# A graph layer and eight experts: the gate of block 18, a run of filler matmuls, and the last expert's second product by tiles of slots

**Profiler page.** The page is one execution under the profiler, slowest core; times in us unless marked ns, Lnnn a source line. Parts: engine busy times, 40 slices in busy tenths (PEclk is TensorE's granted clock), DMA queues, the critical chain, the costliest instruction groups (busy, mean ns, idle before and its releaser), DMA issues.

```text
span 1017.2 us, 23539 instructions
## 1 busy us (share of the span) xinstructions
PE 888.4 (87%) x5312; PEld 773.2 (76%) x5312; DVE 587.8 (58%) x1725; ACT 220.4 (22%) x325; POOL 644.0 (63%) x687
## 2 busy tenths in 40 slices
PE   1498897998998989699899899999999979999994
PEld 1386686886867877677678788878877769999994
DVE  6744364554544554244466565557655633799996
ACT  4011111111111111101121111112111113567562
POOL 3577777777777777277777777777777760022133
PEclk9989899998997999989899999999999998999997
DMA  8434546444446444133534434434334332554640
GB/s 257 131 113 130 177 118 192 118 116 146 120 137 208 119 147 118 55 109 115 145 107 121 148 115 149 116 117 118 116 117 116 114 131 78 177 169 134 198 126 24
DMA packets 75578, 133.85 MB, mean 132 GB/s; under 512 B 19164, under 2 KB 50937, under 8 KB 75431
## 3 DMA queue, kind: packets, MB, share of 16 engines
q0 software_dynamic: 32320, 84.73, 28.4%
q1 hardware_dynamic: 35084, 40.89, 12.8%
q10 hardware_dynamic: 8027, 6.66, 2.1%
HBM read 113.10 MB, written 22.60 MB: 133 GB/s over the span
## 4 chain that ended last, share of the span: by engine, by line
PE 45%; POOL 25%; issue 13%; DMA 9%; DVE 4%; DVEq 1%; ACTq 1%; ACT 0%; SPq 0%; POOLq 0%
POOL ring L528 25%; PE bank L859 13%; PE bank L893 12%; DMA ring<-table,src_rows 8%; PE bank L1044 5%; PE bank L1045 4%; PE bank L1046 4%; PE bank L880 2%; PE bank L939 1%; DVE accum L1256 1%; DMA rows<-in_x 1%; ACTq L707 1%; PE bank L1068 1%; DVE rows L1166 1%; PE bank L882 1%
## 5 line engine op out<-in xcount | busy, mean ns | idle before, releaser
L528 POOL DMA_INDIRECT ring<-table,src_rows x608 | 578.2, 951 | 208.5 <-issue 195.7
L859 PEld LDWEIGHTS bank<-hot,ring 128*128 128x128 f32 x2432 | 352.5, 199 | 147.1 <-DMA ring<-table,src_rows 105.2
L859 PE MATMUL bank<-hot,ring 128*128 128x112 f32 x2432 | 391.4, 290 | 72.7 <-DMA ring<-table,src_rows 55.6
L1256 DVE TENSOR_TENSOR accum<-bank,accum 128x224 f32 x626 | 245.2, 392 | 350.9 <-PE bank L859 333.4
L893 PE MATMUL bank<-weights,accum 128*128 128x256 f32 x1280 | 382.2, 396 | 0.7 <-DVE accum L1256 0.7
L893 PEld LDWEIGHTS bank<-weights,accum 128*128 128x128 f32 x1280 | 209.7, 198 | 7.4 <-DVE accum L1256 0.9
L1252 DVE TENSOR_SCALAR hot<-key_iota,key 128x112 f32<-128x112 f32 x626 | 182.7, 294 | 0.0
L579 POOL DMA_INDIRECT out<-y_out,slot_info x32 | 36.2, 1131 | 137.9 <-DVE y_out L1460 130.9
L643 ACT ACTIVATE turned_rows<-bank 128x256 f32<-128x256 f32 x40 | 15.3, 383 | 412.0 <-PE bank L871 394.5
L661 ACT ACTIVATE accum<-empty_rows 128x2048 f32<-128x2048 f32 x37 | 70.8, 1913 | 87.0 <-PE bank L893 48.0
L1044 PE MATMUL bank<-slot_hi,w_hi 128*128 128x392 f32 x128 | 43.8, 342 | 1.3 <-DVE slot_lo L1466 1.3
(11 more groups left out here) (175 smaller groups left out, 665.4 us busy)
## 6 DMA issues: line engine op xcount, KB each, us to landing
until_experts<-table SPq DMA_DIRECT2D x1280, 1.0 KB
until_experts<-table ACTq DMA_DIRECT2D x1024, 1.0 KB
w_raw<-in_L_ffn_w SPq DMA_DIRECT2D x16, 1024.0 KB, 5.8
ring<-table,src_rows POOLq DMA_INDIRECT x608
dispatched<-empty_rows SPq DMA_DIRECT2D x16, 393.5 KB
weights<-in_L_gnn_W SPq DMA_DIRECT2D x4, 1024.0 KB, 7.5
slot_rows<-dispatched SPq DMA_DIRECT2D x8, 392.0 KB
slot_res<-dispatched SPq DMA_DIRECT2D x8, 392.0 KB
```

Source lines behind the costliest of these rows:

```text
L528: pool.indirect_dma_start(ring[:, q, :], None, table[l], bass.IndirectOffsetOnAxis(ap=src_rows[:, c:c + 1], axis=0),).then_inc(L[l]["slot" ...
L859: last = nc.tensor.matmul(chunk_sum[c % SUMS][:, h, :], rows_in[:, h * 128:(h + 1) * 128], hot[:, c % HOTS, :], start=True, stop=True)
L1256: return V.tensor_tensor(at, chunk_sum[u % SUMS].rearrange("c h (r n) -> c h r n", r=R), at, ALU.add)
```

**Timings so far.**

| what | value |
|---|---|
| median of 3 runs (lowest, highest) | 1018.09 us (1016.75, 1020.52) |
| the profiled execution's own time | 1019.01 us |
| its span in the trace | 1017.2 us |
| PE busy, DVE busy, POOL busy | 888.4, 587.8, 644.0 us |
| granted PE clock, mean | 0.955 of full speed |
| last chunk summed; weight steps of block 19 | until 819.31; 821.22 to 828.37 us |
| last matmul of the last batch's routing ends | 834.99 us |
| first product of expert 0 starts | 853.53 us |
| last expert: second product, 48 matmuls of 392 columns | 993.32 to 1002.15 us |
| last expert: `result` of tiles 0 and 1, of tiles 2 and 3 | 1004.43 to 1007.98, 1007.89 to 1011.32 us |

**Reference program.**

```python
# N, D, R, E = 2500 nodes, 256 values, 8 edge types, 40000 edges; 8 experts of 1024
def rgcn(x, W, self_w, b):
    xW = einsum('ni,rio->rno', x, W)
    return segment_sum(xW[edge_type, src], dst, N) + x @ self_w + b

x = x + rgcn(relu(rgcn(layernorm(x), W1, self_w1, b1)), W2, self_w2, b2)
h = layernorm(x)
probs = softmax(h @ gate_w + gate_b)
idx, prb = argmax(probs), max(probs)            # one expert a row
pos = number of earlier rows of the same expert # row kept while pos < C = ceil(1.25 * N / 8)
buf[idx, pos] = h                               # for the rows kept
ybuf = relu(buf @ w1 + b1) @ w2 + b2            # for each expert
x = x + nan_to_num(ybuf[idx, pos] * prb * kept)
```

**Modification.** Three places change. Block 18 is added to x and taken through the gate after the last chunk, its two turns and its gate matmuls set between the weight steps of block 19, where before PE did them after the last chunk and ahead of these steps. The fillers before the experts are 32 in place of 44 and stand ahead of the branch, right behind the routing. For the last expert the second product is computed with 98 mid columns stationary and 256 columns of w2 moving, once for each of the 4 tiles, so that it lands with slots on partitions: its output needs no `y_cols`, no turn back, and gets its bias from a matmul of ones with `b2`, loaded for it. ACT scales, DVE cleans and POOL sends this expert tile by tile; the expert before it is cleaned and sent in two halves in place of one.

```diff
-WHILE_CHOOSING, WHILE_LOADING = 14, 44
+WHILE_CHOOSING, WHILE_LOADING = 14, 32
...
+            sp.dma_start(last_b2[:, :], io["L0_ffn_b2"][EXPERTS - 1:EXPERTS, :]).then_inc(last_b2_in, 16)
...
@@ POOL
-            send(EXPERTS // 2 - 1, 0)
             for part in range(2):
-                send(EXPERTS // 2 - 1, 1, part)
+                send(EXPERTS // 2 - 1, 0, EXPERTS - 1 + part, range(2 * part, 2 * part + 2), drain=part == 0)
+            for j in range(SLOT_TILES):
+                send(EXPERTS // 2 - 1, 1, EXPERTS + 1 + j, range(j, j + 1))
...
@@ ACT
-            scale(EXPERTS // 2 - 1, 1)
+            act.wait_ge(info_in[1], EXPERTS // 2 * 16)
+            for j in range(SLOT_TILES):
+                act.wait_ge(row_tiles, j + 1)
+                nc.scalar.activation(y_raw[1][:, j, :], row_tile[j], ACT.Copy,
+                                     scale=slot_info[1][:, j, 1:2].bitcast(F32)).then_inc(y_scaled, 1)
...
@@ PE
-                    for k in range(NK - 1) if l == 1 else ():
+                    for k in range(NK - 2) if l == 1 else ():
                         if c == gated_after(k):
                             turn_x(k)
...
-                if l == 1:
-                    gate(NK - 2)
                 for w in range(W_STEPS):
                     weight_step(S, l, NK - 1, w)
+                    if l == 1 and w == W_STEPS // 2:
+                        turn_x(NK - 2)
+                    if l == 1 and w == W_STEPS - 4:
+                        gate(NK - 2)
                 if l == 1:
                     route(LATE_BATCH)
+                    keep_busy(WHILE_LOADING)
 
                 passes = passes_of(pe)
                 with pe.If(passes > 1):
...
-            keep_busy(WHILE_LOADING)
...
-            turn_back(EXPERTS // 2 - 1, 1)
+
+            def row_products(j, t):
+                at = slice(j * SLOT_TILE, (j + 1) * SLOT_TILE)
+                return products(row_tile[j], mid_hi[:, t, at], mid_lo[:, t, at], second_hi[:, t, :], second_lo[:, t, :],
+                                False, t == FT - 1)
+
+            pe.wait_ge(last_b2_in, 16)
+            for j in range(SLOT_TILES):
+                nc.tensor.matmul(row_tile[j], ones[0:1, 0:SLOT_TILE], last_b2[:, :], start=True, stop=False)
+            for t in range(FT):
+                if t % 2 == 0:
+                    pe.wait_ge(mid_split, (EXPERTS - 1) * (FT // 2) + (t // 2 + 1))
+                    pe.wait_ge(w2_split, (EXPERTS - 1) * (FT // 2) + (t // 2 + 1))
+                for j in range(2):
+                    last = row_products(j, t)
+                    if t == FT - 1:
+                        last.then_inc(row_tiles, 1)
+            for j in range(2, SLOT_TILES):
+                for t in range(FT):
+                    last = row_products(j, t)
+                last.then_inc(row_tiles, 1)
...
@@ DVE
                 if l == 1:
-                    add_block(S, NK - 1)
+                    for b in range(NK - 2, NK):
+                        add_block(S, b)
                     route_all(LATE_BATCH)
...
-                if not first:
+                if last:
+                    for j in range(0, SLOT_TILES, 2):
+                        result(half, 0, slice(j, j + 2))
+                elif not first:
                     result(half - (1 - v), 1 - v)
...
-            for j in range(0, SLOT_TILES, 2):
-                result(EXPERTS // 2 - 1, 1, slice(j, j + 2))
+            for j in range(SLOT_TILES):
+                result(EXPERTS // 2 - 1, 1, slice(j, j + 1))
```

More of the change, by code:

```diff
@@ L139, in turned_until @@
 def turned_until(chunk):
-    return (sum(turn_after(b) <= chunk for b in range(NK)), sum(gated_after(k) <= chunk for k in range(NK - 1)))
+    return (sum(turn_after(b) <= chunk for b in range(NK)), sum(gated_after(k) <= chunk for k in range(NK - 2)))
 def normalised_after(k):
@@ L256, in build @@
         y_cols = sb("y_cols", [128, H, SLOTS])
+        last_b2 = sb("last_b2", [1, D])
+        last_b2_hi, last_b2_lo = sb("last_b2_hi", [1, D], R32), sb("last_b2_lo", [1, D], R32)
         y_over, y_under = (sb(name, [SLOT_TILE, SLOT_TILES, D])[:, :, :] for name in ("y_over", "y_under"))
@@ L276, in build @@
         chunk_sum = [bank[4 + i][:, 0:H * KEYS].rearrange("p (h k) -> p h k", h=H) for i in range(SUMS)]
+        row_tile = [bank[4 + j][0:SLOT_TILE, 0:D] for j in range(SLOT_TILES)]
         block_sum = [bank[i][:, 0:D] for i in (2, 3, 7)]
@@ L328, in build @@
         y_done, y_cols_in = sem("y_done"), sem("y_cols_in")
+        last_b2_in, row_tiles = sem("last_b2_in"), sem("row_tiles")
         y_turned, y_scaled, y_result, y_sent = sem("y_turned"), sem("y_scaled"), sem("y_result"), pair("y_sent")
@@ L569, in _, with send @@
             pool.wait_ge(over_out, NK * 16)
-            def send(half, v, part=None):
-                e = half * 2 + v
-                if part is None:
+            def send(half, v, results, tiles=range(SLOT_TILES), drain=False):
+                if drain:
                     pool.drain()
-                pool.wait_ge(y_result, e + 1 + (part or 0))
+                pool.wait_ge(y_result, results)
                 pool.sem_inc(L[1]["claimed"], 1)
-                for j in range(SLOT_TILES) if part is None else range(2 * part, 2 * part + 2):
+                for j in tiles:
                     pool.indirect_dma_start(
@@ L584, in _ @@
                 for v in range(2):
-                    send(half, v)
-            send(EXPERTS // 2 - 1, 0)
+                    send(half, v, half * 2 + v + 1, drain=True)
             for part in range(2):
-                send(EXPERTS // 2 - 1, 1, part)
+                send(EXPERTS // 2 - 1, 0, EXPERTS - 1 + part, range(2 * part, 2 * part + 2), drain=part == 0)
+            for j in range(SLOT_TILES):
+                send(EXPERTS // 2 - 1, 1, EXPERTS + 1 + j, range(j, j + 1))
             for v in range(2):
@@ L683, in route @@
                 for k in range(*BATCHES[j]):
-                    if nth or k == NK - 1:
+                    if nth or k >= NK - 2:
                         take_x(k, nth)
@@ L725, in _ @@
                                 clear(S, b)
-                    for b in range(NK - 1) if l == 1 else ():
+                    for b in range(NK - 2) if l == 1 else ():
                         if u == added_after(b) + 1:
@@ L745, in _ @@
                     route(LATE_BATCH)
-                    send_rows(NK - 1)
+                    for b in range(NK - 2, NK):
+                        send_rows(b)
                 passes = passes_of(act)
@@ L800, in expert @@
                     scale(half - (1 - v), 1 - v)
-                if not last:
-                    slots_high(e + 1)
+                if last:
+                    return
+                slots_high(e + 1)
                 for h in range(H):
@@ L1089, in expert @@
                     turn_back(half - (1 - v), 1 - v)
-                if not last_one:
-                    turn_slots(half + v, 1 - v)
+                if last_one:
+                    return
+                turn_slots(half + v, 1 - v)
                 for ho in range(H):
@@ L1392, in _ @@
                     if l == 1:
-                        for b in range(NK - 1):
+                        for b in range(NK - 2):
                             if c == added_after(b):
```

**Outcome.** Change in run time: -0.28%.

| | before | after |
|---|---|---|
| median of 20 runs (lowest, highest), us | 1018.06 (1016.41, 1021.28) | 1015.46 (1013.14, 1018.60) |
| ratio after to before, 95% interval | | 0.9972 (0.9964 to 0.9981) |
| time of the profiled execution, its span, us | 1019.01, 1017.2 | 1013.82, 1012.1 |
| last chunk's sum starts, us | 818.27 | 818.28 |
| first slots in (SP goes on), us | 846.19 | 845.66 |

A forecast was written before the change was run, and what follows sets the result against it. PE was taken to bound both places, in the first not by useful work, with DVE taking over at the end. Start 3.3 us plus end 1.2 us made 4.5 us off 1018.1, so 1013.5 us, range 1009.8 to 1016.8.

The forecast's parts named there:

- The fillers leave the path: Between routing and first expert: 32 fillers ahead of the branch finish before the slots come, taking 5.3 us off the path.
- The clock falls under the first expert: At the first expert: PE's idle stretch lowers the clock, slowing turns and some products, giving back 2 to 3 us.
- what the start keeps: From the last chunk to the first expert: about 3.3 us of gain kept after the clock's loss.
- Block 18: After the last chunk: its turn and gate, moved between weight steps, spare about 0.8 us of 1.9 us.
- The end: Last experts: DVE becomes the limit and POOL has one scatter left instead of two, ending about 1.2 us earlier.
- The feared outcome: Last expert's row products: stationary loads set 0.18 us pace, tail grows 3 to 4 us; slower overall had chance 0.04.

**Why the prediction was nearly right, and which term was off.**

**What was forecast.** 1013.5 us, a gain of 4.5 us, with a range of 1009.8 to 1016.8; within 0.5% was the likeliest of the three outcomes. Measured: 1015.46 us, inside the range and 0.28% faster. The direction and the mechanisms held; the sum was too large by about 2 us.

**The main cause of the measured outcome.** The gain of 2.6 us has two parts. The end of the kernel gives 1.3 us: alone it took the kernel from 1018.26 us, measured beside it, to 1016.95 us. The rest comes from the fillers, which no longer stand between the first slots and the first expert; moved alone they gave 1.3 us (1018.26 to 1017.0). By the ratios the two parts are 1.6 and 2.2 us, each uncertain by about 1.2 us, so the even split is no more than an estimate. The second part would be larger but for the clock: the fillers now end some 4 us before the slots come, PE is idle, and TensorE's clock falls to its lower level under the first expert. With PE kept busy to the slots (50 fillers, no branch) the clock stayed at the upper level and the time was 1013.18 us, against 1015.12 us for the same kernel with 32 fillers. In the traces of these two the same work, from the start of PE's transposition of the first slots to the end of the first product, took 10.90 and 12.80 us. So the slow clock takes back about 1.9 us.

**The fillers leave the path.** Forecast that the first slots, and not PE, would set the start: they do; PE waited 3.94 us for them, and they came at 845.66 us.

**The clock falls under the first expert.** Forecast from one slow stretch of the kernel before, with 2 to 3 us given back. It does fall, 2.85 us into the idle stretch (forecast: about 2.7), and in the trace of the changed kernel it costs 1.83 us: from the start of the last chunk's sum to the end of the first expert's first product it is 40.19 us there and 38.36 us with 50 fillers, where the clock held.

**The term that was mis-sized is what the start keeps.** The forecast was 3.3 us; the measured 2.6 us less the 1.3 of the end leave about 1.3, block 18's move included. For the two executions that were traced the forecast was not too large: the stretch from the start of the last chunk's sum to the end of the first product took 43.95 us before and 40.19 after, 3.76 us less. The step that failed is that a single execution was taken as the kernel's: the 5.3 us between the slots and the end of the fillers came from a trace in which the clock was low for 6.8 us and 88 filler records took 12.91 us. With block 18 moved alone, the same fillers met a slow stretch of 3.4 us and took 11.72, so that there were about 1.2 us less to give. On the other side the slow stretch was 6.8 us in the trace of the changed kernel and 10.2 us in that with the fillers moved alone, where the first product ended 42.07 us after the last chunk's sum began, 1.9 us less than before and not 3.3. How often each of these stretches occurs is not shown, so it stays open whether they make up all of the missing 2 us. The Trainium skill, "TensorE: Matmul & The Clock Gate", section "What's actually happening", says that the number of matmuls that one and the same kernel runs at the lower clock differs from run to run. The traces here agree as far as they go, though each is of a kernel of its own: behind the branch the same 44 fillers met slow stretches of 3.4, 6.8 and 6.8 us, and with 32 fillers ahead of it the stretch was 6.8 us once and 10.2 once.

**Block 18.** Forecast 0.8 us; the slots came 0.54 us earlier after the last chunk (27.38 us against 27.92). With only block 18 moved nothing shows in the time (ratio 0.9996, 0.9985 to 1.0006).

**The end.** Forecast: DVE is the limit, a single tile takes 2.2 us, PE's products 0.12 us each, one scatter less at the end, 1.2 us gained. Measured: DVE is never idle there, 2.1 to 2.4 us a tile, 0.12 us a product, and 1.29 us less from the turn back of the expert before last to the end. All of it is the scatter: DVE is done 18.8 us after that turn back in both kernels, and the last scatter then begins 0.92 us later in place of 2.19. The feared outcome, that the loads of the stationary operand set a pace of 0.18 us, did not come about: with a new operand of 98 columns loaded ahead of each product of 256 columns the 96 products still went at 0.12 us each.

**What stays open.** The traced execution with 50 fillers and no branch is 6.4 us shorter than that of the kernel before (5.6 us at the start, 0.85 at the end, where its clock fell once more for 3.4 us); the medians give 4.8 (interval 3.5 to 6.0 by the ratio). Of the difference, 1.0 us is that the traced execution of before (1019.01 us) lay above its kernel's median (1018.01 us, measured beside), and 0.6 us that the other (1012.55 us) lay below its own (1013.18 us). Longer fillers in the trace of before may be a part of it; what else sets one execution apart from another was not traced. The last chunk's sum began between 817.8 and 820.8 us in eight traces, and this scatter ahead of the change is larger than what is left.

**What to carry to other kernels.**

Where filler matmuls hold the clock, place them so that PE is busy up to the moment at which the data arrive: ending 4 us early cost 1.9 us here, and ending 5 us late cost what the fillers overran. A branch on PE ahead of the fillers, even one not taken, was 3.2 to 3.6 us of idle time, so it should be passed while something else is waited for anyway. Before a gain is summed from one trace, look for the parts of it that depend on the clock, and price them as a spread: the same fillers took 11.7 or 12.9 us.

**What the runs showed of the hardware that was not expected.**

- Between the routing and the first expert the slow stretches of the granted clock were 3.4, 6.8 or 10.2 us long in seven traces. That a stretch could last 10.2 us, with PE back at work for the last nine of them, was not expected.
- The clock can fall again after it has come back: with 20 fillers behind the branch it came back at about 842 us, PE was then busy for 3.88 of 6 us, and it was low for another 3.4 us.
- The clock fell even with PE busy throughout: with 50 fillers it was low for 3.4 us from about 990.7 us on, in the last expert, where PE had just run four bias matmuls whose stationary operand is a single row (1.96 us) and the first row products. Four other traces ran the same instructions there without a fall, so what brought it down is not shown.
- The branch that is not taken, with the load of its condition, left PE idle for 3.2 to 3.6 us in the four traces with the fillers behind it; with the fillers ahead of it they began right behind the routing.
